# The end of the first batch's solve: a table load, two TensorE products, a key rounding and the score keys change places

## The diff under test

Five moves, with the work itself the same:

- ScalarE: the table load for the logarithm and exponential comes after the copy of factor row 4 instead of after row 6; then row 5, the query norms, row 6.
- TensorE: only replication products 0 and 1 of batch 1 precede the two warm-up products and the solution's transposes; product 2 follows the head outputs.
- VectorE: `key_rows`, the rounding remainder of the context keys (`kxS`), goes from before the elimination to after the substitution, ahead of the outputs; only its wait for the context keys stays, since the elimination reuses their banks.
- VectorE: the reciprocal for GpSimd's second step, `last_pivot(1)`, goes ahead of the last scan.
- ScalarE: the scaled score keys come batch by batch: batch 0 before the head squares, the first half of batch 1 after the head norms, the rest after the cross queries, ahead of the copies of batch 1's replication products.

```diff
 # TensorE
             pe.wait_ge(s["kx_sb"], NQ)
             front(1, ("rep", 0))
             pe.wait_ge(s["factors_kept"], DH - 1)
-            for n in range(1, 3):
-                front(1, ("rep", n))
+            front(1, ("rep", 1))
             pe.wait_ge(s["eliminated"], 1)
             keep_warm(5, 2)
             solutions(0)
             head_outputs(0, range(DH))
+            front(1, ("rep", 2))
             head_squares(0)
 # ScalarE, end of front(1)
                 else:
-                    factors(range(4, DH - 1))
+                    factors(range(4, 5))
                 nc.scalar.preload_act_table_set(LNEXP)
 # ScalarE
             front(1)
+            factors(range(5, 6))
             query_norms(1)
-
-            act.wait_ge(s["kxS_ready"], 1)
-            for b in range(B):
-                for qd in range(NQ):
+            factors(range(6, DH - 1))
+
+            def score_keys(b, qds):
+
+                act.wait_ge(s["kxS_ready"], 1)
+                for qd in qds:
                     for a in range(4):
                         A(KS[:, b, qd, a, :], f(kxS[:, qd, b * C:(b + 1) * C]), ACT.Copy,
                           scale=hmask[:, qd, a:a + 1]).then_inc(s["act_chain"], 1)
                         count["act_chain"] += 1
+
+            def rest_keys(b):
+
                 act.wait_ge(s["act_chain"], count["act_chain"])
                 copy(Kr[:, b, :, :, 0:CR].rearrange("p q a n -> p (q a) n"),
                      f(KS[:, b, :, :, P:C]).rearrange("p q a n -> p (q a) n"), "ks_ready")
+            score_keys(0, range(NQ))
+            rest_keys(0)
             head_squares(0)
             head_norms(0)
+            score_keys(1, range(2))
             layer_rstd(1)
             x1_columns(0)
             cross_queries(0)
+            score_keys(1, range(2, NQ))
+            rest_keys(1)
             regularised(1)
             rep_copies(1)
 # VectorE, scans
+                    if n == NR - 1:
+                        last_pivot(1)
                     recurrence(b, n, places[n % 3])
                     if n == NK + 2:
                         last_pivot(0)
-                last_pivot(1)
                 dve.wait_ge(s["kv_ready"], DH * (b + 1))
 # VectorE
             scans(0)
-            key_rows()
             states_copied(0)
+            dve.wait_ge(s["kx_sb"], NQ)
             for k in range(DH):
                 eliminate_first(k)
             substitute_first()
+            key_rows()
             outputs(0)
```

## What the kernel has to compute

```python
# attention: per token and head, two 8x8 states and a linear solve
h_kk = fexp * h_kk + jnp.einsum('bhi,bhj->bhij', bkt, kt)
h_kv = fexp * h_kv + jnp.einsum('bhi,bhj->bhij', bkt, vt)
A = h_kk + diag_lamb
qs = cg_solve(A, qt, CG_ITERS)
ot = jnp.einsum('bhi,bhij->bhj', qs, h_kv)
...
# layer
x = _layernorm(x + attn(x), axis=-1)
x = _layernorm(x + cross_attn(x, ctx, ctx), axis=-1)
x = _layernorm(x + experts(x), axis=-1)
```

## The kernel as it stood

| what | before |
|---|---|
| time, median of 3 runs | 384.54 us (384.19 to 385.13) |
| time of the profiled execution | 385.33 us |
| its span in the profile | 383.5 us |
| busy: TensorE, VectorE, ScalarE, GpSimd | 88%, 79%, 61%, 45% |
| TensorE clock granted, mean | 0.967 of full speed |
| chain that ended last | PE 68%, DVE 15%, ACT 8%, issue 4%, POOL 4% |

### One profiled run, no edit

One profiled execution on the slowest core, in us unless ns is written; L12 is line 12 of the kernel. 1 busy time (PEld: TensorE's weight loads), 2 busy tenths in 40 slices (PEclk: granted clock), 3 DMA queues, 4 the chain that ended last, 5 costly groups with the idle time before them and its releaser, 6 DMA issues.

```text
span 383.5 us, 5349 instructions
## 1 busy us (share of the span) xinstructions
PE 338.2 (88%) x1712; PEld 242.4 (63%) x1712; DVE 301.8 (79%) x558; ACT 234.1 (61%) x416; POOL 171.4 (45%) x184
## 2 busy tenths in 40 slices
PE   8997632977979789999999998899899999999994
PEld 4363111333533468999768898459798888888874
DVE  4799888778799889999869687463576688888865
ACT  2576535925348565565378525664775878777864
POOL 4807877600500005253324189505557896345413
PEclk9999865999899999999999999999999999999999
DMA  7100000000410001222124334203323223332212
GB/s 191 35 2 1 1 0 1 0 0 6 107 56 0 0 2 28 83 88 79 56 57 113 108 110 141 82 2 110 110 84 88 82 76 91 111 108 75 66 55 57
DMA packets 19180, 23.59 MB, mean 62 GB/s; under 512 B 6696, under 2 KB 8640, under 8 KB 19152
## 3 DMA queue, kind: packets, MB, share of 16 engines
q1 hardware_dynamic: 19152, 23.25, 20.6%
HBM read 22.68 MB, written 0.56 MB: 61 GB/s over the span
## 4 chain that ended last, share of the span: by engine, by line
PE 68%; DVE 15%; ACT 8%; issue 4%; POOL 4%; ACTq 0%; DVEq 0%; POOLq 0%
PE PS L720 14%; PE PS L706 7%; PE PS L707 7%; PE PS L708 7%; PE PS L739 3%; PE PS L738 3%; PE PS L740 3%; PE PS L497 3%; PE PS L581 2%; PE PS L560 2%; PE PS L594 2%; PE PS L548 2%; DVE Akv L1375 2%; PE PS L587 2%; DVE nmx L1540 2%
## 5 line engine op out<-in xcount | busy, mean ns | idle before, releaser
L1271 POOL TENSOR_TENSOR w1H<-wrep,onesq 128x512 fp32r<-128x512 f32 x32 | 41.5, 1296 | 167.8 <-PE PS L708 119.7
L1063 ACT ACTIVATE hid<-PS,b_sb 128x512 f32<-128x512 f32 x72 | 48.6, 687 | 46.1 <-PE PS L708 45.7
L720 PEld LDWEIGHTS PS<-wrep,hid 128*128 128x128 f32 x544 | 70.6, 191 | 6.5 <-issue 1.6
L720 PE MATMUL PS<-wrep,hid 128*128 128x128 f32 x544 | 71.8, 275 | 0.4 <-ACT hid L1063 0.4
L706 PE MATMUL PS<-x2H,w1H 128*128 128x512 f32 x126 | 55.2, 438 | 0.2 <-ACT hid L1063 0.2
L707 PE MATMUL PS<-x2L,w1H 128*128 128x512 f32 x126 | 49.5, 393 | 0.0
L708 PE MATMUL PS<-x2H,w1L 128*128 128x512 f32 x126 | 49.4, 392 | 0.0
L1742 DVE TENSOR_TENSOR OsbR<-PS,hidR 128x512 fp32r<-128x512 f32 x56 | 38.7, 691 | 12.8 <-ACT hidR L1077 11.1
L1073 ACT ACTIVATE PS<-PS,b_sb 128x512 f32<-128x512 f32 x56 | 37.1, 662 | 16.9 <-PE PS L708 12.7
L1273 POOL TENSOR_TENSOR w1L<-wrep,w1H 128x512 fp32r<-128x512 f32 x32 | 41.9, 1310 | 2.5
L497 PE MATMUL PS<-xT_sb,wrep 128*128 128x512 f32 x52 | 28.9, 659 | 11.6 <-ACT qinv L910 11.1
(11 more groups left out here) (309 smaller groups left out, 707.8 us busy)
## 6 DMA issues: line engine op xcount, KB each, us to landing
wrep<-in_w1T SPq DMA_DIRECT2D x32, 256.0 KB, 2.8
wrep<-in_w2T SPq DMA_DIRECT2D x18, 256.0 KB, 2.7
gateT<-gate_rows SPq DMA_DIRECT2D x14, 256.0 KB, 3.2
Akk<-in_w2T SPq DMA_DIRECT2D x4, 256.0 KB, 3.9
Akv<-in_w2T SPq DMA_DIRECT2D x4, 256.0 KB, 3.9
M<-in_w2T SPq DMA_DIRECT2D x4, 256.0 KB, 4.0
xT_sb<-in_xT SPq DMA_DIRECT2D x2, 256.0 KB, 2.8
x_sb<-in_xTok SPq DMA_DIRECT2D x1, 512.0 KB
```

Source lines behind the costliest of these rows:

```text
L720: last = mm(PS[:, y_bank(u), t * P:(t + 1) * P], hid[:, u % 2, c, t * P:(t + 1) * P], w2_sb[:, u % 2, c, :], start=(c == 0), stop=(c == FC ...
L1063: A(hid[:, u % 2, c, :], PS[:, h_bank(b, n), :], ACT.Gelu, bias=b1_sb[:, u % 2, c:c + 1]).then_inc(s["gelu_ready"], 1)
L1271: Gp.tensor_tensor(chunks(w1H), chunks(w1_sb), bc(onesq[:], 1, FC), ALU.mult).then_inc(wh_ready[k], 1)
```

## Measured

New time over old: 0.9933, so faster.

The changed kernel took 383.04 us (median of 13 executions, 382.30 to 384.03) beside 385.13 us of the kernel before (13 executions, 384.19 to 387.36); the ratio is 0.9933 with a 95% interval of 0.9915 to 0.9952. The profiled execution took 382.30 us, with a span of 380.5 us and a mean granted TensorE clock of 0.973.

The account below looks back on a forecast made before the run. VectorE and GpSimd bound the elimination, TensorE the solve's end. Outputs 2.35 us earlier less a likely 1.1 of losses gave about 1.3 us: 383.2 us predicted, range 381.8 to 385.0; faster 0.52, same 0.35, slower 0.13.

Parts of the forecast that it names:

- The solve ends 1.5 us earlier: End of elimination: rounding's 1.43 us leaves VectorE's path, elimination starts 0.9 us earlier, 0.58 us GpSimd wait goes; ends near 67.5.
- a longer instruction of the same kind ended soon after the rounding: GpSimd beside the key rounding: claimed as a sign, with the 1.79 us for 196 elements, that the rounding holds GpSimd up.
- TensorE is ready first and the outputs begin 2.35 us earlier: Solve's end: norms come 4.5 us earlier, rounding fills 1.43 of the 2.39 us wait, outputs begin near 69.0.
- First loss: Before the transposes: the moved rounding may hold GpSimd's last 0.67 us instruction, which they need, costing about 0.8 us.
- Second loss: Head outputs: TensorE idles 2.5 us before the transposes; if its clock falls they start at half rate, up to 1.5 us more.
- barely faster than VectorE's supply: Head outputs on TensorE, 5.23 us: claimed to have little slack over VectorE's supply, so a fallen clock would cost time.
- Third loss: ScalarE's last score keys delay the copies of the replication products by a few tenths of a us.
- The sum: Whole kernel: 2.35 us gained less a likely 1.1 lost leaves about 1.3 us.
- The expert stage passed the gain on whole: Expert stage behind the change: should pass on the whole gain of about 1.3 us.

Follow-up runs that it names:

- TensorE's release alone: Kernel before with only the table load after row 4, norms between rows 5 and 6, product 2 behind the head outputs: 382.47 us beside 385.22, ratio 0.9928.

## Review

### Why the prediction was right

**The main cause.** The kernel is faster because VectorE's outputs of the first batch begin 2.22 us earlier: 34.27 us from the start of the 12th scan in place of 36.49. Behind them the two traces take nearly the same (score maxima 14.11 us beside 14.17, then 33.98 beside 34.00 to the first logits, then 240.75 beside 240.85). Two things held the outputs back, and the change lifts both. One is TensorE, which started its replication products and warm-up late and had them ahead of the solution's transposes. With only the table load, the query norms and the third product put elsewhere, the outputs began at 35.15, 1.34 us earlier. The other is the end of the solve. With only the key rounding behind the solve, the early reciprocal and the spread score keys, the outputs began at 35.5 to 35.9, 0.6 to 1.0 us earlier, since TensorE's passes then ended later than the solution. Together with the first part it adds 0.88 us.

**The times of the parts, and luck in them.** TensorE's release alone took 382.47 us beside 385.22 (ratio 0.9928, 0.9900 to 0.9956), as much as the whole change gains. But only 1.34 us of that is the outputs; 1.26 us is the score maxima, which there ran at full clock. The solve's side alone (rounding, reciprocal and score keys) took 387.28 us, slower than the kernel before (ratio 1.0048, 1.0029 to 1.0067). With half of its late score keys behind ScalarE's copies it took 383.17 us beside 384.90, faster (0.9954, 0.9937 to 0.9971). So it is not the earlier solve that made it slow. The late keys cost it 1.2 us directly, and its two traces show low clock in later stretches, which the trace with the keys moved does not.

**The solve ends 1.5 us earlier: right.** It was forecast from the rounding's 1.43 us leaving the path and from GpSimd being held by it. Measured 1.59 us (34.10 to 32.51, from the 12th scan's start). VectorE's elimination began 1.02 us earlier (forecast 0.9). GpSimd's instruction that stood beside the rounding fell from 1.79 to 0.60 us and ended 2.00 us earlier (forecast about 2), and VectorE's wait for GpSimd of 0.58 us is gone. One reading behind it is not in the rows as worded: that a longer instruction of the same kind ended soon after the rounding. It is the 1.79 us one itself that ended 0.47 us after the rounding; the longer one, of 224 elements, ran 8 us before it and took 0.67 us. With the reciprocal back in its old place the solution was ready at 32.90, so the rounding's place makes 1.20 us of the gain and the reciprocal adds 0.39. The rounding reads two operands from SBUF, and the place where it holds GpSimd moved with it: a 16-element instruction there takes 1.29 us where it took 0.22. The Trainium skill, "SBUF — State Buffer", section "Who interferes with whom", says that a VectorE instruction with two SBUF inputs contends with a GpSimd instruction that reads SBUF; the 1.79 and the 1.29 us agree.

**TensorE is ready first and the outputs begin 2.35 us earlier: right.** TensorE's release came 4.6 us earlier (forecast 4.5), and its transposes then waited 1.76 us for the solution. The outputs began 2.22 us earlier. What is missing is the rounding, which took 1.69 us and not 1.43, less the solve's extra tenth.

**First loss, GpSimd's last part held for 0.8 us: did not come.** That instruction had begun 0.26 us before the rounding and took 0.67 us as ever. VectorE paid instead: its rounding took 0.26 us longer than in its old place, and 1.68 to 1.71 us in five more traces with the rounding there.

**Second loss, up to 1.5 us for a fallen clock in the head outputs: the clock fell, the time did not follow.** The granted clock was 0.70 from 69.30 to 75.00 us, yet the 16 passes took 5.24 us, beside 5.23 at full clock in the kernel before and in the changed kernel with half of the late keys behind the copies. VectorE gives them eight products in 4.87 us, about one in 0.6 us, and the passes kept pace with that. The step that failed is that the passes are "barely faster than VectorE's supply": even partly at 1.2 GHz they kept up.

**Third loss, a few tenths for late score keys ahead of the replication copies: too small.** The keys cost 1.2 us: with half of them behind the copies the stretch of the score maxima shrank from 14.11 to 12.91 us and the kernel took 381.42 us (ratio to before 0.9909, 0.9878 to 0.9939). Beside the kernel before this loss is not seen, because there the same stretch took 14.17 us for another reason: TensorE ran part of it at 1.2 GHz (granted clock 0.72 from 94 to 100 us, 1.00 after the change).

**The sum.** It was 2.35 less 1.1, 1.3 us; the medians differ by 2.09 us and the ratio says 2.6. The gains had the right size. Of the losses two came to little (the clock 0.01 us, the rounding beside GpSimd's last part 0.26 us on VectorE), and one was larger than said, but met a stretch that had been slow before. The cancelling of these two in the score maxima was not foreseen and is luck. So is part of the hit on the time, 383.04 us beside 383.2: the forecast was taken from 384.54 us, the median of three executions, and in the larger set the same kernel took 385.13, so a gain 0.8 us larger than forecast met a start 0.6 us higher. The expert stage passed the gain on whole, as forecast: from the first logits to the span's end 240.75 us beside 240.85.

**What stays open.** Why TensorE's clock falls in one stretch of one kernel and not in another. Before a fall it had idled: 1.76 and 1.57 us around the transposes ahead of the head outputs after the change, 1.50 us ahead of the transposes of the cross attention's normalised output in the first trace of the solve's side alone. But idle time does not settle it: the kernel before idles 1.51 us at that same place without a fall, and the changed kernel with half of the late keys behind the copies idles 1.67 and 1.57 us ahead of the head outputs and keeps a clock of 1.00 there. The traces show where it falls and what that costs, not what would prevent it. That the solve's side alone is slower than the kernel before is shown (387.28 us); in its second trace, of 387.91 us, 4.1 us more than before pass around the experts' start at a low clock. Ten of its twelve executions took 386.7 to 388.0 us at a mean granted clock of 0.957 to 0.960, and two took 385.5 and 385.7 us at 0.963, which fits; why this is its usual case was not tried. Of the kernel before, four of 13 executions took 387.1 to 387.4 us, and no trace shows what these had.

### What to carry to other kernels

When a stage ends on two engines, find both limits; the later one decides when the next stage begins. Here TensorE's earlier release alone gave 1.3 us and the earlier solve alone 0.6 to 1.0, the latter because the release itself waits on copies of the solve's factor rows; both together gave 2.2. Work that is put into a wait can still cost, through what reads its result: the key rounding went behind the solve, the score keys that read it had to follow, and the last of them delayed ScalarE's copies some 25 us further on, by 1.2 us. And compare traces from a landmark ahead of the change, stretch by stretch, with the granted clock beside each: stretches that seem equal can have two different reasons.

### What the runs showed of the hardware that was not expected

- More than half of a stretch at 1.2 GHz cost nothing where another engine supplied the work: at a mean granted clock of 0.70 the 16 passes of the head outputs took 5.24 us, at 1.00 they took 5.23.
- Where TensorE is what the others wait for, it costs much: around the experts' start, in one execution of the solve's side alone (key rounding behind the solve, early reciprocal, spread score keys) two stretches of 4.9 and 9.9 us ran at 0.55 and 0.71, and from the score maxima to the end it took 4.1 us longer than the kernel before.
- The rounding on VectorE, which begins 0.26 us into a GpSimd instruction of 0.67 us, took 0.26 us longer than in its old place, and the GpSimd instruction no longer at all; in the other order, GpSimd beginning 0.11 us later, GpSimd was lengthened from 0.60 to 1.79 us.
